# Expert outputs scattered to token order tile by tile, plain loads in the last stage, and three of its sums on GpSimd

## The chip, the cores and the metric

One core of a Trainium2 chip runs the whole program. The metric is device time in microseconds (us), the median of three runs. Five engines work side by side, each on its own queue of instructions and in its order: TensorE (PE in the profile, its weight loads PEld), VectorE (DVE), ScalarE (ACT), GpSimd (POOL) and SyncE (SP), which here only issues DMAs.

## The reference

The program is one transformer sandwich on 4096 tokens of width 128 (4 x 1024). After two attention blocks each token's row w goes through a mixture of experts: a gate gives 8 probabilities, the best 2 experts are chosen, and their two outputs are weighed and summed. A layer norm, a gain and a shift follow, then the residual w, a last layer norm and the residual x. The part that the change touches is:

```python
probs = softmax(xt @ gate_w + gate_b)
top_v, top_i = top_k(probs, 2)                  # 2 of 8 experts for each token
combine = sum(one_hot(top_i, 8) * top_v[..., None], axis=1)
out = 0
for e in range(8):
    h = gelu(xt @ W1[e] + b1[e]) @ W2[e] + b2[e]
    out = out + combine[:, e:e+1] * h
x = x + layernorm(out, ln2_g, ln2_b)            # x here is w
# outside:  x0 + layernorm(x)
```

The kernel computes only the two chosen experts of each token.

## The kernel before

The two attention blocks (`first_rows`, `attend`) take the first 1364 us or so. What follows is `sparse_tail`, in three stages. Tokens stand in 8 blocks of 512 (`NBLK`, four groups of 128 rows, `HQ`), and the rows for the experts in 23 tiles of 512 (`TILES`).

**Enter.** The last blocks of w are made, and the gate's choice. `positions` (L867) computes for each token and each of its two choices k the row of the DRAM tensor `xs` ("expert_rows") that it goes to. Each expert has a region of rows there. GpSimd scatters the rows of w (`kept_u`) with one indirect DMA for each group of 128 tokens and each k: 48 of them in `attend` (L753), the last 16 in the tail (L1639). SyncE fills each region's last tile up (L1274) and a spare stretch behind the regions (L1268), so that whole tiles can be read. `route_tiles` (L1461) finds which tile belongs to which expert, then, behind the signals `routed` and `bias_made`, where each token's two results will stand (`out_pos`, L1492 to L1499).

**Tile.** For tile t SyncE loads the rows (`x_tok`, L1296) and the expert's weights (L1301, L1289), two tiles deep. The steps of each engine are a list that every tile repeats (`TILE_STEPS`, L1111), where "x_lo+1" is a step of the next tile and "rows_out-2" of the tile two before:

```python
"pe": ("h0", "h1", "h2", "h3", "turn_x+1", "back-2", "y-1"),
"act": ("y_out-2", "gelu0", "gelu1", "hi0", "gelu2", "hi1", "gelu3", "x_hi+1", "hi2", "hi3"),
"dve": ("lo0", "lo1", "rows_out-2", "x_lo+1", "lo2", "lo3"),
```

TensorE turns the rows (`turn_x`, L1360), multiplies by W1 in four parts (`h0` to `h3`, three matmuls each, L233 to L235), by W2 (`y`), and turns the result back (`back`, L1380). Operands are split into a high and a low part: `x_hi` and `hi0` to `hi3` on ScalarE, `x_lo` (L1563) and `lo0` to `lo3` (L1568) on VectorE. `h0` waits for `x_lo` of its tile. `rows_out` (L1574) copies the finished rows from PSUM to `y_tok`, and SyncE stores them to the DRAM tensor `ys` ("expert_out") in tile order (`store_tile`, L1282). GpSimd has nothing to do in this stage after the `ln2_b` adds at its start (`add_shift`, L1623).

**Leave.** The last stage goes over the 8 blocks, with two buffers of each kind. The order on each engine is sorted by the block's number plus the figure in `LEAVE` (L1102). For each block GpSimd gathers the two result rows of every token from `ys` into `got` with 8 indirect DMAs (L1655). It starts only when all tiles are stored. `weigh` (ACT, L1430) scales the first, `mix` (DVE, L1579) adds the second scaled, `stats1`, `root1`, `scale1`, `norm1` are the layer norm, `gain` (L1594) and `add_w` (L1600) apply the gain and add w, `stats2` to `norm2` are the last norm, `out` (L1605) adds x, and SyncE stores the block (L1313). `gather` of block n waits for `mix` of block n-2 (the buffer).

## Time and profile before

| what | us |
|---|---|
| median of three runs (range) | 1697.12 (1696.23 to 1700.29) |
| the profiled execution's own time | 1696.06 |
| its span, first to last instruction | 1694.1 |
| first `x_tok` load of the tile stage issued, from the span's start | 1433.80 |
| last `rows_out` of the tile stage starts | 1590.99 |
| first gather of the leave stage starts | 1595.09 |

The span is what the trace shows; some 2 us lie around it. Times in the rows below count from the span's start. A row of the timeline gives start, duration, engine, line, operation and tiles, and in brackets the idle time of the engine ahead of it with what ended it. Starts that stand 0.08 before the end of the instruction ahead are the engine's own overlap.

### The profile page before, as it was taken

What the parts mean: (1) busy time and instruction counts of PE and PEld (TensorE: products, weight loads), DVE (VectorE), ACT (ScalarE), POOL (GpSimd) and SP (SyncE); (2) the same over time, 40 slices, a digit from 0 to 9 for tenths busy, and PEclk for the clock granted to TensorE, in tenths of its full rate; (3) what the DMA queues carried; (4) which work ended last, traced back from release to release, by engine and by line L of the source; (5) the groups of instructions that cost most, each with busy time, mean ns of one, the idle gap of its engine ahead of it and who ended that gap; (6) DMA issues with size and microseconds to landing.
All of it is one profiled execution on the core that took longest, in us unless ns stands there. A gap on an engine that the chain in (4) does not pass through costs nothing. (4 is left out here: it accounts for less than half of the span.)

```text
span 1694.1 us, 27483 instructions
## 1 busy us (share of the span) xinstructions
PE 1430.4 (84%) x9143; PEld 719.1 (42%) x9143; DVE 1293.1 (76%) x2665; ACT 1096.6 (65%) x2256; POOL 529.9 (31%) x597
## 2 busy tenths in 40 slices
PE   3389999989989999999999999999999841999500
PEld 3245555545545443434344333434344221788400
DVE  4378887877877988999999999999999123556355
ACT  4036676766666646777777687777777730899444
POOL 5114534524533421422032032214122405000274
PEclk9569999999999979999999999999999965999855
DMA  6402241321321213123221122212210123788422
GB/s 168 143 28 73 87 129 47 111 81 48 106 86 48 84 34 105 53 83 90 68 66 53 40 72 62 57 53 77 68 44 33 58 78 105 230 246 253 115 63 70
DMA packets 105821, 148.95 MB, mean 88 GB/s; under 512 B 13236, under 2 KB 63164, under 8 KB 105680
## 3 DMA queue, kind: packets, MB, share of 16 engines
q1 hardware_dynamic: 100348, 138.18, 27.8%
q0 software_dynamic: 4096, 8.40, 1.7%
q8 instruction: 73, 1.20, 0.3%
q10 hardware_dynamic: 1236, 0.62, 0.2%
q14 instruction: 68, 0.56, 0.1%
HBM read 78.70 MB, written 67.13 MB: 86 GB/s over the span
## 5 line engine op out<-in xcount | busy, mean ns | idle before, releaser
L474 ACT ACTIVATE at_probs<-at_b 128x512 f32<-128x512 f32 (+3 forms) x1792 | 865.6, 557 | 396.3 <-PE at_b L411 390.6
L593 DVE TENSOR_REDUCE at_mx<-at_a 128x1 f32<-128x512 f32 (+3 forms) x1664 | 992.2, 661 | 89.7 <-PE at_a L393 29.5
L411 PE MATMUL at_b<-fq,km 64*128 64x512 f32 (+3 forms) x1792 | 674.0, 442 | 16.8 <-ACT at_probs L474 13.2
L388 PE MATMUL at_a<-km,fq 64*128 64x512 f32 (+2 forms) x1664 | 551.5, 456 | 57.4 <-DMA fq<-rest 35.3
L411 PEld LDWEIGHTS at_b<-fq,km 64*128 64x128 f32 x1792 | 298.9, 188 | 403.9 <-ACT at_probs L474 341.2
L424 PE MATMUL at_pv<-at_probs,at_vst 128*32 128x512 f32 (+3 forms) x3584 | 443.3, 567 | 0.0
L388 PEld LDWEIGHTS at_a<-km,fq 64*128 64x128 f32 x1664 | 275.8, 193 | 151.7 <-DVE at_mx L593 90.1
L747 POOL TENSOR_SCALAR_AFFINE_SELECT at_probs<-at_probs 128x512 f32<-128x512 f32 x128 | 81.2, 634 | 299.0 <-ACT at_probs L474 298.5
L1655 POOL DMA_INDIRECT t_got<-expert_out,t_out_pos x64 | 62.9, 984 | 171.2 <-issue 170.9
L424 PEld LDWEIGHTS at_pv<-at_probs,at_vst 128*32 128x32 f32 x3584 | 71.3, 109 | 103.9 <-ACT at_probs L474 50.0
L393 PE MATMUL at_a<-half_mask,half_ident 64*128 64x128 bf16 (+1 forms) x768 | 111.2, 254 | 0.0
L1568 DVE TENSOR_TENSOR t_hid_lo<-t_hid,t_hid_hi 128x512 fp32r<-128x512 f32 x92 | 61.4, 688 | 60.4 <-ACT t_hid_hi L1421 60.4
L741 POOL COPY at_vst<-tokens 128x256 f32<-128x256 f32 x32 | 12.6, 394 | 173.7 <-PE at_pv L424 173.7
L1416 ACT ACTIVATE t_hid<-t_bank_h,t_bias 128x512 f32<-128x512 f32 x92 | 63.0, 687 | 2.7 <-PE t_bank_h L235 2.6
L753 POOL DMA_INDIRECT expert_rows<-kept_u,route_pos x48 | 46.7, 972 | 50.0 <-DVE route_pos L875 37.2
L393 PEld LDWEIGHTS at_a<-half_mask,half_ident 64*128 64x128 bf16 x768 | 44.0, 101 | 27.8 <-issue 18.5
L1421 ACT ACTIVATE t_hid_hi<-t_hid 128x512 fp32r<-128x512 f32 x92 | 55.4, 634 | 0.0
L641 POOL TENSOR_TENSOR at_rstd<-at_mean_var,pow_cols 128x4 f32<-128x4 f32 x26 | 5.2, 202 | 147.0 <-DVE at_mean_var L501 147.0
L1579 DVE SCALAR_TENSOR_TENSOR t_z<-t_got,route_weight,t_weighed 128x128 f32<-128x128 f32 x32 | 9.1, 347 | 46.8 <-ACT t_weighed L1430 46.8
L479 ACT ACTIVATE at_osb<-at_pv 128x512 f32<-128x512 f32 x64 | 39.4, 615 | 6.3 <-PE at_pv L424 2.0
L233 PE MATMUL t_bank_h<-t_x_t_hi,t_w 128*128 128x512 f32 x92 | 37.0, 402 | 3.2 <-issue 1.7
L641 POOL TENSOR_TENSOR at_turned_hi<-at_t,pow_cols 128x512 fp32r<-128x512 f32 x18 | 18.7, 1039 | 66.2 <-DVE at_t L532 66.2
(235 smaller groups left out, 1249.2 us busy)
## 6 DMA issues: line engine op xcount, KB each, us to landing
t_w<-w_parts SPq DMA_DIRECT2D x46, 512.0 KB, 4.5
sums<-at_osb SPq DMA_DIRECT2D x64, 256.0 KB, 2.0
fq<-query SPq DMA_DIRECT2D x128, 96.0 KB
km<-key SPq DMA_DIRECT2D x128, 96.0 KB
w_parts<-at_parts SPq DMA_DIRECT2D x16, 512.0 KB, 2.9
query<-at_q_hi SPq DMA_DIRECT2D x24, 256.0 KB, 3.1
key<-at_k_hi SPq DMA_DIRECT2D x24, 256.0 KB, 3.8
t_x_tok<-expert_rows SPq DMA_DIRECT2D x23, 256.0 KB, 4.7
```

Source lines behind the costliest of these rows:

```text
L388: mm = pe.matmul(scores, fq[g][rows_, qt * P:(qt + 1) * P], km[g][rows_, first:first + k, kh * HALF:kh * HALF + w], start=True, stop=not d ...
L393: mm = pe.matmul(scores[:, :, w - P:w], half_ident[rows_, i, :], half_mask[rows_, i, None, :].broadcast_to([PAIR, k, P]), start=False, sto ...
L411: pe.matmul(b_bank[k % B_BANKS][:, 0:w], km[g][rows_, j % 2, kt * P:(kt + 1) * P], fq[g][rows_, q0:q0 + w], start=True, stop=True).then_in ...
L424: mm = pe.matmul(pv_bank[HW * j:HW * (j + 1), HALF - w:HALF], vst[s % 2][:, kt, j, :], probs[n % PROBS][:, j, 0:w], start=(kt == 0), stop= ...
L474: act.activation(probs[t % PROBS][:, j, 0:w], b_bank[k % B_BANKS][:, 0:w], ACT.Exp).then_inc(exp_done, 1)
L593: dve.tensor_reduce(mx[:, kh, qt, heads[0]:heads[0] + k], bank_of(step)[:, 0:k * w].rearrange("p (k w) -> p k w", k=k), AX.X, ALU.max).the ...
L747: pool.affine_select(block_, block_, [[0, GH], [1, P]], ALU.is_ge, 0.0, base=0, channel_multiplier=-1).then_inc(masked, 1)
L753: pool.indirect_dma_start(out=xs[:, :], out_offset=bass.IndirectOffsetOnAxis(ap=routing["pos"][:, k, t:t + 1], axis=0), in_=kept_u[:, t, : ...
L1416: op = act.activation(hid[:, f, :], h_bank[f][:, :], ACT.Gelu, bias=bias[:, n, f:f + 1])
L1421: op = act.activation(hid_hi[i][:, f, :], hid[:, f, :], ACT.Identity)
L1568: op = dve.tensor_tensor(hid_lo[i][:, f, :], hid[:, f, :], hid_hi[i][:, f, :].bitcast(F32), ALU.subtract)
L1655: pool.indirect_dma_start(out=got[i][:, k, t, :], out_offset=None, in_=ys[:, :], in_offset=bass.IndirectOffsetOnAxis(ap=out_pos[:, k, n * ...
```

## The change

- A row that is scattered to `xs` is now 132 floats (`ROW`): the 128 of w, then a number (`NT*P` + token) and the `xs` row of the token's first choice. `kept_u` becomes a view of the wider `kept`. GpSimd sets the added columns at the start of `attend`; `positions` writes the second with one more copy.
- The fill rows come from a constant in DRAM (`filler`) in place of `x_rows`, with numbers past the tokens' own.
- In the tile stage VectorE has a new step, `dest`, between `rows_out` and `x_lo`. From the tile's two added columns and from the row numbers `at_rows` (made once in `route_tiles`) it finds where each row's result goes in `ys`: row `token` for a first choice, `NT*P + token` for a second.
- SyncE's `store_tile` is gone. GpSimd stores each tile with four indirect DMAs (`put_rows`), one for each 128 rows.
- In the leave stage the gathers are gone; SyncE loads each block's two parts with plain DMAs (`load_rows`). `gain`, `add_w` and `out` move from VectorE to GpSimd, with the same figures in `LEAVE`. The six operations for `out_pos` are gone.

```diff
+ROW = D + 4
 LEAVE = {
     "act": {"weigh": .39, "root1": .61, "norm1": .92, "root2": 2.22, "norm2": 2.46},
-    "dve": {"mix": .61, "stats1": .76, "scale1": .98, "gain": 1.42, "add_w": 1.83, "stats2": 2.19, "scale2": 2.59,
-            "out": 3.34},
-    "pool": {"gather": 0},
+    "dve": {"mix": .61, "stats1": .76, "scale1": .98, "stats2": 2.19, "scale2": 2.59},
+    "pool": {"gain": 1.42, "add_w": 1.83, "out": 3.34},
 }
...
-    "dve": ("lo0", "lo1", "rows_out-2", "x_lo+1", "lo2", "lo3"),
+    "dve": ("lo0", "lo1", "rows_out-2", "dest+1", "x_lo+1", "lo2", "lo3"),
+    "pool": ("put_rows-2",),
...
             pool.memset(routing["seen"][:, 0, :], 0.0).then_inc(init, 1)
+            pool.memset(kept[:, :, D + 1:ROW], 0.0).then_inc(init, 1)
+            pool.tensor_copy(kept[:, :, D:D + 1], ids[:, :, None]).then_inc(init, 1)
...
+    then(dve.tensor_copy(kept[:, at, D + 1:D + 2], R["pos_f"][:, 0, at].rearrange("p (t a) -> p t a", a=1)))
     return dve.tensor_copy(R["pos"][:, :, at], R["pos_f"][:, :, at])
...
-                sp.dma_start(xs[bass.ds(at, TILE), :].rearrange("(t p) d -> p t d", p=P),
-                             x_rows[:, 0:HQ, :]).then_inc(fill_put, 16)
+                sp.dma_start(xs[bass.ds(at, TILE), :], filler[e * TILE:(e + 1) * TILE, :]).then_inc(fill_put, 16)
...
                 after(sp, "tile", "pe", "turn_x", t - 2)
+                after(sp, "tile", "dve", "dest", t - 2)
                 sp.dma_start(x_tok[t % 2][:, :, :],
...
+            def load_rows(n):
+                after(sp, "leave", "dve", "mix", n - 2)
+                for k in range(2):
+                    sp.dma_start(got[n % 2][:, k, :, :],
+                                 ys[k * NT * P + n * TILE:k * NT * P + (n + 1) * TILE, :].rearrange("(t p) d -> p t d", p=P)
+                                 ).then_inc(gathered[n % 2], 16)
+
+            for s, last in zip(y_stored, (TILES + 1, TILES)):
+                sp.wait_ge(s, 16 * HQ * (last // 2))
+            load_rows(0)
+            load_rows(1)
+            for n in range(2, NBLK + 5):
+                if n < NBLK:
+                    load_rows(n)
+                if n >= 5:
+                    store_rows(n - 5)
...
                 dve.tensor_copy(route[:, TILES:2 * TILES], expert_f[:, :]).then_inc(routed, 1)
+                then(dve.tensor_tensor(at_rows[:, :, :], first_f[:, :, None].broadcast_to([P, TILES, HQ]),
+                                       col("lane", HQ)[:, None, :].broadcast_to([P, TILES, HQ]), ALU.add))
...
+                elif step == "dest":
+                    dve.wait_ge(x_landed[i], 16 * (n // 2 + 1))
+                    if n >= 4:
+                        dve.wait_ge(y_stored[i], 16 * HQ * (n // 2 - 1))
+                    then(dve.tensor_tensor(own[i][:, :], x_tok[i][:, :, D + 1], at_rows[:, n, :], ALU.is_equal))
+                    then(dve.scalar_tensor_tensor(own[i][:, :], own[i][:, :], -float(NT * P), x_tok[i][:, :, D],
+                                                  ALU.mult, ALU.add))
+                    op = dve.tensor_copy(out_row[n % 4][:, :], own[i][:, :])
                 elif step == "rows_out":
                     after(dve, "tile", "pe", "back", n)
                     if n >= 2:
-                        dve.wait_ge(y_stored[i], 16 * (n // 2))
+                        dve.wait_ge(y_stored[i], 16 * HQ * (n // 2))
...
-                elif step == "gather":
...
+                elif step == "put_rows":
+                    after(pool, "tile", "dve", "rows_out", n)
+                    passed()
+                    after(pool, "tile", "dve", "dest", n)
                     passed()
                     for t in range(HQ):
...
+                        pool.indirect_dma_start(out=ys[:, :],
+                                                out_offset=bass.IndirectOffsetOnAxis(ap=out_row[n % 4][:, t:t + 1], axis=0),
+                                                in_=y_tok[i][:, t, :], in_offset=None).then_inc(y_stored[i], 16)
+                elif step == "gain":
+                    after(pool, "leave", "act", "norm1", n)
+                    pool.tensor_tensor(z[i][:, :, :], z[i][:, :, :], row(rows["ln2_g"]), ALU.mult).then_inc(done["pool"], 1)
```

## Rows read from the trace of the kernel before

**Rows 1.** Busy time by stretch: us, then each engine, PEclk, DMA share, GB/s.
```profile
1455.40:1582.10 126.70, 126.70 (x643) 106.70 (x641) 75.67 (x121) 115.39 (x201) 0.00 (x0) 1.00 0.84 239
1595.09:1694.10 99.01, 0.00 (x0) 0.00 (x0) 47.15 (x216) 41.18 (x113) 62.94 (x64) 0.50 0.24 64
```
**Rows 2.** Groups by line in the leave stage: count, busy us, mean ns, idle before.
```profile
L1655 POOL DMA_INDIRECT t_got<-expert_out,t_out_pos x64 | 62.9, 984 | 171.2 <-issue 170.9 <-DVE t_z L1579 0.3
```
**Rows 3.** Timeline of the leave stage: blocks 0 and 1, then the end.
```profile
1606.48 1.28 ACT L1430 ACTIVATE t_weighed<-t_got,route_weight 128x128 f32<-128x128 f32 x4 [16.24 <-DMA t_got<-expert_out,t_out_pos]
...
1616.52 1.28 ACT L1430 ACTIVATE t_weighed<-t_got,route_weight 128x128 f32<-128x128 f32 x4 [3.85 <-DMA t_got<-expert_out,t_out_pos]
...
1620.78 0.17 DVE L1458 RECIPROCAL t_l_scale<-t_l_root 128x4 f32<-128x4 f32 x1
1620.98 0.16 DVE L1459 SCALAR_TENSOR_TENSOR t_l_shift<-t_l_mv,t_l_scale 128x4 f32<-128x4 f32 x1
...
1621.18 1.65 ACT L1435 ACTIVATE t_z<-t_z,t_l_shift,t_l_scale 128x128 f32<-128x128 f32 x4 [0.56 <-DVE t_l_shift L1459]
...
1622.73 0.28 ACT L1392 ACTIVATE t_l_root<-t_l_mv,pow_cols 128x4 f32<-128x4 f32 x1
...
1678.83 1.28 ACT L1430 ACTIVATE t_weighed<-t_got,route_weight 128x128 f32<-128x128 f32 x4 [4.21 <-DMA t_got<-expert_out,t_out_pos]
...
1690.65 0.69 DVE L1605 TENSOR_TENSOR t_z_out<-t_joined,x_rows 128x512 f32<-128x512 f32 x1 [1.71 <-ACT t_joined L1440]
```
**Rows 4.** Timeline of one tile in steady state: PE's `h0`, VectorE, PE's next `h0`.
```profile
1572.90 0.39 PE L233 MATMUL t_bank_h<-t_x_t_hi,t_w 128*128 128x512 f32 x1
...
1577.41 0.68 DVE L1574 COPY t_y_tok<-t_bank_o 128x512 f32<-128x512 f32 x1
...
1578.01 0.68 DVE L1563 TENSOR_TENSOR t_x_t_lo<-t_bank_x,t_x_t_hi 128x512 fp32r<-128x512 f32 x1
...
1579.23 0.39 PE L233 MATMUL t_bank_h<-t_x_t_hi,t_w 128*128 128x512 f32 x1
```
**Rows 5.** Timeline of the first tile: `x_lo`, and `h0` that waits for it.
```profile
1438.35 0.69 DVE L1563 TENSOR_TENSOR t_x_t_lo<-t_bank_x,t_x_t_hi 128x512 fp32r<-128x512 f32 x1 [19.17 <-ACT t_x_t_hi L1409]
1439.19 0.77 PE L233 MATMUL t_bank_h<-t_x_t_hi,t_w 128*128 128x512 f32 x1 [1.50 <-DVE t_x_t_lo L1563]
```
**Rows 6.** Timeline: the last three `rows_out` of the tile stage.
```profile
1583.74 0.68 DVE L1574 COPY t_y_tok<-t_bank_o 128x512 f32<-128x512 f32 x1
...
1586.80 0.69 DVE L1574 COPY t_y_tok<-t_bank_o 128x512 f32<-128x512 f32 x1 [1.17 <-PE t_bank_o L1380]
...
1590.99 0.69 DVE L1574 COPY t_y_tok<-t_bank_o 128x512 f32<-128x512 f32 x1 [3.50 <-PE t_bank_o L1380]
```
**Rows 7.** Timeline, GpSimd and VectorE beside each other in the routing.
```profile
1414.70 1.12 DVE L1487 TENSOR_TENSOR t_bias_parts<-t_one_hot,biases 128x920 f32<-128x920 f32 x1
1414.97 1.68 POOL L1639 DMA_INDIRECT expert_rows<-kept_u,route_pos  x1 [0.30 <-issue]
```
**Rows 8.** DMA issues by line: count, KB each, median us from issue to landing.
```profile
expert_out<-t_y_tok SPq DMA_DIRECT2D x23, 256.0 KB, 5.1
t_got<-expert_out,t_out_pos POOLq DMA_INDIRECT x64, 2.5
```
**Rows 9.** Chain that ended last, at the tile stage's start: start us, us, what.
```profile
1433.80 2.72 DMA t_x_tok<-expert_rows
```
**Rows 10.** Timeline of GpSimd in `attend`: the gain of another norm.
```profile
1274.95 1.28 POOL L641 TENSOR_TENSOR at_y<-at_y,ln_g 128x512 f32<-128x512 f32 x1 [0.18 <-POOL at_y L641]
```
**Rows 11.** Timeline near the start: GpSimd and VectorE beside each other.
```profile
19.40 1.89 POOL L1806 TENSOR_TENSOR fixed<-fixed,pow_cols 70x1024 fp32r<-70x1024 f32 x1
19.56 1.75 DVE L1043 SCALAR_TENSOR_TENSOR first_shift<-first_mean_var,first_scale 128x4 f32<-128x4 f32 x1
```
**Rows 12.** VectorE's first reduce in `attend`; then SyncE's waits (total, times, longest).
```profile
71.56 21.87 DVE L593 TENSOR_REDUCE at_mx<-at_a 128x2 f32<-128x256 f32 x40 [23.56 <-POOL at_vst L653]
...
SPq L1294 <- DMA expert_rows<-kept_u,route_pos: 5.5, 1, 5.5
```

More of the change, by code:

```diff
@@ L239, in attend @@
            half_mask, km, fq, x_rows, kept_u, wo, bo, wv, bv, wqk, bqk, rows, gate_w, gate_b, gw, tri, rank, table, pows, W1,
-           W2, w_parts, routing, xs):
+           W2, w_parts, routing, xs, kept, ids):
     steps = program()
@@ L579, in rows_step @@
                     after(dve, "rank", n)
-                    return positions(dve, then, R, table, bank_of(("rank", s, n)), k)
+                    return positions(dve, then, R, table, kept, bank_of(("rank", s, n)), k)
             for step in steps:
@@ L864, in count_chosen, with positions @@
     return op
-def positions(dve, then, R, table, ranks, b):
+def positions(dve, then, R, table, kept, ranks, b):
     at = slice(b * TB, (b + 1) * TB)
@@ L1169, in sparse_tail @@
         top, total, probs, seen, pos = R["top"], R["total"], R["probs"], R["seen"], R["pos"]
-        moved, before_all = sb("moved", [P, E]), sb("before_all", [P, 2, NT])
-        out_pos = sb("out_pos", [P, 2, NT], mybir.dt.uint32)
+        at_rows, own = sb("at_rows", [P, TILES, HQ]), two("own", [P, HQ])
+        out_row = [sb(f"out_row{i}", [P, HQ], mybir.dt.uint32) for i in range(4)]
         count, filled = sb("count", [P, E]), sb("filled", [P, E])
@@ L1207, in sparse_tail @@
                           + [("leave",) + s for s in block_order(LEAVE, who, range(NBLK))])
-        signals = {who: [s for s in l if s[1] not in ("scatter", "gather")] for who, l in order.items()}
+        signals = {who: [s for s in l if s[1] not in ("scatter", "put_rows")] for who, l in order.items()}
         number = {who: {s: i + 1 for i, s in enumerate(l)} for who, l in signals.items()}
@@ L1280, in _ @@
             firsts, experts = {}, {}
-            def store_tile(t):
-                after(sp, "tile", "dve", "rows_out", t)
-                sp.dma_start(ys[t * TILE:(t + 1) * TILE, :].rearrange("(t p) d -> p t d", p=P),
-                             y_tok[t % 2][:, :, :]).then_inc(y_stored[t % 2], 16)
             def load_w2(t):
@@ L1305, in _, with store_rows @@
                     load_w2(t - 1)
-                if t >= 4:
-                    store_tile(t - 4)
             load_w2(TILES - 1)
-            for t in range(TILES - 4, TILES):
-                store_tile(t)
-            for n in range(NBLK):
-                after(sp, "leave", "dve", "out", n)
+            def store_rows(n):
+                after(sp, "leave", "pool", "out", n)
                 sp.dma_start(out_v[:, n * HQ:(n + 1) * HQ, :], z_out[n % 2][:, :, :]).then_inc(stored[n % 2], 16)
+            def load_rows(n):
[13 more added lines that the diff above has]
+                    store_rows(n - 5)
             for s in stored:
@@ L1554, in _ @@
                     after(dve, "enter", "pe", "rank", n)
-                    op = positions(dve, then, R, table, y_bank, n // 2)
+                    op = positions(dve, then, R, table, kept, y_bank, n // 2)
                     if n == NBLK - 1:
@@ L1576, in _ @@
                     after(dve, "leave", "act", "weigh", n)
-                    after(dve, "leave", "dve", "add_w", n - 2)
+                    after(dve, "leave", "pool", "add_w", n - 2)
                     for t in range(HQ):
@@ L1583, in _ @@
                     k = int(step[-1]) - 1
-                    after(dve, "leave", "dve", ("mix", "add_w")[k], n)
+                    after(dve, "leave", ("dve", "pool")[k], ("mix", "add_w")[k], n)
                     after(dve, "leave", "dve", f"scale{k + 1}", n - 2)
@@ L1591, in _ @@
                     op = scale_shift(l_root[k][i], l_mv[k][i], l_scale[k][i], l_shift[k][i])
-                elif step == "gain":
-                    after(dve, "leave", "act", "norm1", n)
-                    op = dve.tensor_tensor(z[i][:, :, :], z[i][:, :, :], row(rows["ln2_g"]), ALU.mult)
-                elif step == "add_w":
-                    after(dve, "leave", "dve", "gain", n)
-                    if n == 0:
-                        dve.wait_ge(shifted, NBLK)
-                    after(dve, "leave", "dve", "out", n - 2)
-                    op = dve.tensor_tensor(joined[i][:, :, :], z[i][:, :, :], block_of(kept_u, n), ALU.add)
-                elif step == "out":
-                    after(dve, "leave", "act", "norm2", n)
-                    if n >= 2:
-                        dve.wait_ge(stored[i], 16 * (n // 2))
-                    op = dve.tensor_tensor(z_out[i][:, :, :], joined[i][:, :, :], block_of(x_rows, n), ALU.add)
                 op.then_inc(done["dve"], 1)
@@ L1652, in _ @@
                     passed()
                     for t in range(HQ):
-                        for k in range(2):
-                            pool.indirect_dma_start(out=got[i][:, k, t, :], out_offset=None, in_=ys[:, :],
-                                                    in_offset=bass.IndirectOffsetOnAxis(
-                                                        ap=out_pos[:, k, n * HQ + t:n * HQ + t + 1], axis=0)).then_inc(gathered[i], 16)
+                        pool.indirect_dma_start(out=ys[:, :],
[4 more added lines that the diff above has]
+                    pool.tensor_tensor(z[i][:, :, :], z[i][:, :, :], row(rows["ln2_g"]), ALU.mult).then_inc(done["pool"], 1)
+                elif step == "add_w":
+                    after(pool, "leave", "pool", "gain", n)
+                    passed()
+                    if n == 0:
+                        pool.wait_ge(shifted, NBLK)
+                        passed()
+                    after(pool, "leave", "pool", "out", n - 2)
+                    pool.tensor_tensor(joined[i][:, :, :], z[i][:, :, :], block_of(kept_u, n),
+                                       ALU.add).then_inc(done["pool"], 1)
+                elif step == "out":
+                    after(pool, "leave", "act", "norm2", n)
+                    passed()
+                    if n >= 2:
+                        pool.wait_ge(stored[i], 16 * (n // 2))
+                    pool.tensor_tensor(z_out[i][:, :, :], joined[i][:, :, :], block_of(x_rows, n),
+                                       ALU.add).then_inc(done["pool"], 1)
```

65 lines of the change are left out of this document (29 added, 36 removed).

## The prediction, made before the change was run

> **What bounds the kernel now.** I read the table of stages first. In the steady part of the tile stage [rows 1] TensorE is busy for 126.70 of 126.70 us at clock 1.00 while GpSimd is idle: the stage is TensorE's. In the leave stage TensorE does nothing and GpSimd is busy for 62.94 of 99.01 us, VectorE for 47.15, ScalarE for 41.18. The groups by line say what GpSimd does there: 64 gathers of 0.984 us, all the idle time before them being issue [rows 2]. With 0.30 us of issue ahead of each (the bracket in [rows 7]) a gather costs 1.28, eight of them 10.3. The timeline shows the same: `weigh` of block 0 starts at 1606.48 and of block 7 at 1678.83, 10.34 us a block [rows 3]. So the leave stage runs at the pace of the gathers, and the other engines wait for them.
>
> What would set the pace if the rows came at once? ScalarE's order puts `weigh` of the next block behind `norm1` of this one and `root2` of the one before. `weigh`, `mix`, `stats1`, `root1`, `scale1`, `norm1`, `root2` are therefore one serial loop, and the timeline has it once undisturbed: `weigh` of block 1 starts at 1616.52, `root2` of block 0 ends at 1622.73 + 0.28 = 1623.01 [rows 3]. The loop is 6.49 us long against 10.34.
>
> **The change part by part.**
>
> *Start.* VectorE's first reduce in `attend` was released by GpSimd's setting up [rows 12]. Two small GpSimd operations go ahead of that. A 128x4 operation is 0.16 us here and its follower starts 0.20 after it [rows 3], so +0.3 for two of them with GpSimd's hand-over; bounds 0 (absorbed later) and 0.6. `positions` grows by one small copy ahead of the scatter: +0.2, on the path once, in the tail. Together +0.5.
>
> *Fill and routing.* The fills become copies from DRAM to DRAM, which no row prices. Their cover: SyncE waited 5.5 us for the scatters after the fills had landed [rows 12], so each may take 5.5 us more for nothing. `at_rows` and the lost `out_pos` steps lie in time in which VectorE waits 19.17 us for the first tile [rows 5]. Nothing.
>
> *Tile stage, VectorE.* `dest` is three small dependent operations, and it stands in VectorE's queue ahead of `x_lo`, `lo2` and `lo3`; TensorE's `h0` waits for `x_lo`. In steady state `rows_out` starts at 1577.41 and `x_lo` at 1578.01 with no gap [rows 4], so all of `dest` pushes `x_lo`: three starts 0.20 apart, the follower overlapping 0.08 (the overlap in [rows 4]), 0.5 us. How much room is there? `x_lo` ends at 1578.69, `h0` starts at 1579.23: 0.54 us [rows 4]. When `h0` really waits, it starts at 1439.19 after an `x_lo` that ended at 1439.04, 0.15 behind it [rows 5]. The room is then 0.39 at most and 0.5 needs 0.1 more; I take 0.2, since TensorE's first matmul after a wait is longer (0.77 against 0.39, though part of that is the clock). The delay repeats: from one `h0` to the next `x_lo` leads a chain (`gelu`, `hi`, `lo1`, `rows_out`), so a late `h0` makes the next `x_lo` late by as much. With 20 tiles in which `rows_out` and `dest` stand together: +4 us. Bounds: 0 (the room suffices) and 0.6 a tile, 12 us (no room, and GpSimd's work holding one of the three).
>
> *Tile stage, GpSimd and SyncE.* A tile's four `put_rows` cost 4 x 1.28 = 5.1 us of GpSimd against a tile of 6.33 (1579.23 - 1572.90, [rows 4]): they fit, in time in which it was idle. The nearest row of an indirect DMA beside a VectorE operation with two inputs in SBUF is 1.68 long, not 0.98 [rows 7]; one such a tile makes 5.8, which still fits. The new wait of `rows_out` is for the rows of two tiles before: 0.69 copy, 5.1 issue and 5.1 landing (a direct store in this stage, [rows 8]) are 10.9 of the 12.66 there are, so it is not late. SyncE loses an issue and its new wait for `dest` is for a step of two tiles before. Weights are issued two tiles ahead. Nothing.
>
> *Drain.* The last three tiles end faster than GpSimd can issue: `rows_out` at 1583.74, 1586.80 and 1590.99 [rows 6]. From 1584.4 on, twelve DMAs 1.28 apart: the last starts 11 x 1.28 later, at 1598.5, and lands 2.5 later [rows 8], at 1601.0. Then SyncE's loads: the nearest is a 256 KB load of the tile stage's start, 2.72 from issue to landing [rows 9]; two in a row, I take 3.5 (bounds 2.7 and 5.1). `weigh` of block 0 starts at 1604.5; before it was 1606.48 [rows 3]. So nearly all that the early gathers would win here, the puts' backlog takes.
>
> *Leave stage, period.* The loads of block n wait for `mix` of n-2, nearly two periods ahead, and are not late. VectorE loses `gain`, `add_w`, `out`; GpSimd takes them at 1.28 us [rows 10] against 0.69 [rows 3], 3.84 a block, within any period. They are not in the loop. But they disturb it: a 128x4 operation on VectorE with two inputs in SBUF, started 0.16 after a GpSimd operation, took 1.75 us and ended with it [rows 11], where the same kind takes 0.16 [rows 3]. The loop has two places of that kind, the start of `mix` and the second operation of `scale1`. GpSimd is busy 3.84 of some 7 us, 55%, and a VectorE operation that meets it waits half of 1.28 on average: 2 x 0.55 x 0.64 = 0.7. Period 6.49 + 0.65 = 7.1. Bounds 6.4 (no meeting, and VectorE rid of `add_w` between `stats1` and `scale1`) and 7.7 (one full wait each time). The Trainium skill, page "SBUF — State Buffer", section "Who interferes with whom", has this as a rule that speaks against the change: a VectorE instruction with two SBUF inputs and a GpSimd instruction that reads SBUF exclude each other, the later one waiting in full. By that rule the period is the 7.1 above, without it 6.5. The trace agrees with it in the 1.75 us.
>
> *Leave stage, end.* From `weigh` of block 7 to the end of the span 1694.1 - 1678.83 = 15.3 us passed [rows 3]. The three sums are on this path: 3 x (1.28 - 0.69) = 1.8, and 0.2 for each hand-over to GpSimd (0.18 in [rows 10]): 17.7; bounds 17 and 19. Stores wait behind loads in SyncE's queue (block n's store behind block n+5's load, so behind `mix` of n+3); only `out` of n+2 needs them, a good period later, and behind the last three blocks' stores nothing queues. Nothing.
>
> *Sum.* 1604.5 + 7 x 7.1 + 17.7 = 1671.9; +4 in the tile stage, +0.5 at the start: a span of 1676.4. The profiled execution took 1.96 us more than its span (1696.06), and the median 1.06 more than that execution: **1679.5 us** for the median, 17.6 less than 1697.12.
>
> **The rivals.**
>
> *1. `dest` costs the tile stage more.* If the room is gone for another reason (GpSimd's issue holding `dest`'s operations, or `x_lo` already late) each tile loses 0.6 to 1.0 us, 12 to 20 in place of 4: 1688 to 1696. For it: 0.39 us of room is little, and the stage has no other slack. Against: VectorE operations beside GpSimd's indirect DMAs kept their length in the leave stage (0.17 and 0.16 in [rows 3], with gathers running).
>
> *2. No meeting between VectorE and GpSimd, and room for `dest`.* Period 6.4, no loss in the tile stage: 1679.5 - 4.9 - 4 = about 1670.
>
> *3. The puts become the bound: slower.* If each of the four puts is held as the 1.68 one was, a tile costs GpSimd 4 x 1.98 = 7.9 us; `rows_out` then waits for them, and 21 tiles lose 1.6 each: 33 in place of 4, 1709. It decides the sign from (17.6 + 4) / 21 = 1.0 us a tile on, 1.84 us for each DMA. For it: VectorE runs `lo0` to `lo3`, two SBUF inputs each, and DMA is at 0.84 of its share in this stage [rows 1], where the gathers ran at 0.24. Against: VectorE is busy 75.67 of 126.70 us [rows 1], and only a DMA that starts during one of four operations a tile is held.
>
> *4. It doesn't do what it says:* the plain loads take the place of the gathers as the bound. They would have to land later than two periods less `weigh` and `mix`, some 11 us after issue, which no 256 KB transfer here does [rows 8, 9]. Time as now. I give it 2%.
>
> **How the numbers follow.** About 0.3%, 5 us, is what a measurement of this kernel can tell from no change: faster is under 1692, slower over 1702. Forecast (1672 to 1686) 0.64. Rival 1, 0.15: 0.11 faster, 0.04 same. Rival 2, 0.10, faster. Rival 3, 0.09: 0.07 slower, 0.01 same, 0.01 faster. Rival 4, 0.02, same. Together faster 0.86, same 0.07, slower 0.07. The range takes in rival 2 and most of rival 1: 1668 to 1692.
>
> **What would show it.** In the changed profile: `h0` to `h0` 6.5 us in the tile stage and `dest` between `rows_out` and `x_lo` (6.33: the room sufficed; 7 and more: rival 1 or 3, told apart by whether VectorE waits at `rows_out` for GpSimd's rows). Four puts in under 6 us. The last put landing some 10 us after the last `rows_out`. `weigh` to `weigh` about 7.1, with `mix` or `scale1` operations of over 0.5 us beside GpSimd's sums; 6.4 says that they don't meet, 8 and more that something else entered the loop. What would make it wrong most: a wait in the tile stage, where each 0.1 us counts twenty times.

## The result, and the profile of the changed kernel

The changed kernel takes 1725.47 us (median of 8 runs, 1720.11 to 1727.87), the kernel before 1696.66 beside it (8 runs, 1695.12 to 1700.29). The ratio is 1.0162, with an interval of 1.0147 to 1.0177: slower by 1.6%, 29 us, where 1679.5, 17.6 us less, was predicted. The profiled execution has a span of 1726.9 us and a time of 1728.67.

A cut by stages says where the time went. The first two marks are ScalarE's first `x_hi` of the tile stage and `weigh` of block 0, the others `weigh` of block 7 and the end of the span, each read from the timeline:

| stage, us | before | after | difference |
|---|---|---|---|
| span's start to first `x_hi` | 1437.7 | 1436.5 | -1.2 |
| first `x_hi` to first `weigh` (tiles and drain) | 168.8 | 212.0 | +43.2 |
| `weigh` of block 0 to `weigh` of block 7 | 72.4 | 54.1 | -18.2 |
| `weigh` of block 7 to the end | 15.3 | 24.3 | +9.0 |

The block periods won 18.2 of the 22.7 us that they were to win. The tile stage lost 43.2 us, and the end 9.0. The windows of the changed kernel, 126 us of its tile stage and then six blocks of its leave stage (us, busy time of PE, PEld, DVE, ACT, POOL with counts, PEclk, DMA share, GB/s):

```profile
1453.80:1580.00 126.20, 108.59 (x483) 87.54 (x482) 64.20 (x135) 88.16 (x152) 57.88 (x59) 0.91 0.61 188
1654.60:1702.62 48.02, 0.00 (x0) 0.00 (x0) 39.29 (x142) 28.03 (x82) 22.11 (x18) 0.50 0.28 82
```

Against [rows 1] TensorE is no longer busy throughout: 108.6 of 126.2 us, with 483 instructions where there were 643 in nearly the same time, and its mean granted clock is 0.91 instead of 1.00. Something makes TensorE wait. The waits from 1400 us on name it (engine, line, what was waited for: us in total, times, longest):

```profile
PE t_bank_h L233 <- issue: 26.5, 11, 3.6
DVE t_own L1581 <- DMA expert_out<-t_y_tok,t_out_row: 25.2, 10, 3.7
```

`t_own` is the first instruction of `dest`. Ten times VectorE stands in front of it until the scattered rows of an earlier tile have landed, 25.2 us together. TensorE's 26.5 us at `h0`, which the profile puts down to issue, are the same time passed on: `x_lo` stands behind `dest` in VectorE's list, and `h0` waits for `x_lo`. The wait is the one in the diff, `if n >= 4: dve.wait_ge(y_stored[i], ...)`: there are four lists of destinations, so `dest` of tile n may write its list only when the scatters of tile n-4 are through with it. The timeline of two tiles of the changed kernel:

```profile
1541.10 0.69 DVE L1589 COPY t_y_tok<-t_bank_o 128x512 f32<-128x512 f32 x1
...
1542.67 0.96 POOL L1651 DMA_INDIRECT expert_out<-t_y_tok,t_out_row  x1 [5.14 <-DVE t_out_row L1584]
...
1546.46 0.96 POOL L1651 DMA_INDIRECT expert_out<-t_y_tok,t_out_row  x1 [0.30 <-issue]
...
1548.14 0.68 DVE L1589 COPY t_y_tok<-t_bank_o 128x512 f32<-128x512 f32 x1
...
1551.25 0.16 DVE L1581 TENSOR_TENSOR t_own<-t_x_tok,t_at_rows 128x4 f32<-128x4 f32 x1 [2.43 <-DMA expert_out<-t_y_tok,t_out_row]
...
1551.78 0.69 DVE L1570 TENSOR_TENSOR t_x_t_lo<-t_bank_x,t_x_t_hi 128x512 fp32r<-128x512 f32 x1
...
1552.57 0.47 PE L233 MATMUL t_bank_h<-t_x_t_hi,t_w 128*128 128x512 f32 x1 [2.43 <-issue]
...
1558.07 0.69 DVE L1589 COPY t_y_tok<-t_bank_o 128x512 f32<-128x512 f32 x1 [0.20 <-PE t_bank_o L1394]
...
1558.68 0.15 DVE L1581 TENSOR_TENSOR t_own<-t_x_tok,t_at_rows 128x4 f32<-128x4 f32 x1
```

`rows_out` copies a tile's rows at 1541.10. GpSimd's four scatters follow, the last issued at 1546.46, and at 1551.25 its rows have landed: 10.15 us after the copy began. `dest`, one place behind the next `rows_out`, was due at 1548.74 and starts at 1551.25. From there `x_lo`, `h0`, and the chain of the tile take 6.82 us to the next `rows_out`, at 1558.07, whose rows the `dest` after the next one waits for. So there is a loop over two tiles, `rows_out` to landed rows to `dest` to `rows_out`, 16.97 us long, where two tiles of before took 12.66 [rows 4]. The pair shown loses 4.3 us. From `rows_out` of tile 0 to that of tile 18 there are nine pairs with one such wait each: 155.4 us (1456.89 to 1612.31), where the kernel before took 114.0 (1457.04 to 1571.08), 17.3 a pair instead of 12.7. That is 41.4 us of the stage's 43.2; the tenth wait, of 1.0 us, stands in the last tiles. The `dest` between (1558.68) doesn't wait because the loop has made room for it.

Behind each wait there is a second loss. The same stretch in windows (columns as above):

```profile
1543.60:1549.80 6.20, 6.20 (x33) 5.15 (x31) 2.50 (x4) 5.77 (x10) 3.00 (x5) 1.00 0.80 232
1549.80:1552.57 2.77, 0.34 (x2) 0.03 (x1) 1.25 (x5) 0.69 (x1) 2.16 (x3) 1.00 0.48 160
1552.57:1557.00 4.43, 4.43 (x13) 3.37 (x14) 1.79 (x3) 2.96 (x5) 1.62 (x2) 0.61 0.59 177
1557.00:1560.40 3.40, 3.40 (x21) 2.94 (x19) 2.96 (x8) 2.35 (x5) 0.75 (x1) 1.00 0.45 154
```

After 2.43 us without a matmul the granted clock of the next 4.43 us is 0.61, mostly the lower of the two levels (1.2 GHz), and the 12 matmuls of `h0` to `h3` take those 4.43 us. In the tile before they took 2.72 (1543.63 to 1546.35). Behind the other eight of the nine waits it is the same: a granted clock of 0.50 to 0.63 over the 4.4 us that follow.

In the leave stage one block of the changed kernel looks like this (after a first one of 6.1 us blocks take 7.3 or 8.4 us here; this is one of the long ones):

```profile
1685.87 1.26 POOL L1656 TENSOR_TENSOR t_z<-t_z,ln_g 128x512 f32<-128x512 f32 x1 [3.97 <-ACT t_z L1449]
1685.89 1.26 ACT L1444 ACTIVATE t_weighed<-t_got,route_weight 128x128 f32<-128x128 f32 x4
...
1686.23 0.92 DVE L1473 SCALAR_TENSOR_TENSOR t_l_shift<-t_l_mv,t_l_scale 128x4 f32<-128x4 f32 x1
1687.18 3.24 DVE L1594 SCALAR_TENSOR_TENSOR t_z<-t_got,route_weight,t_weighed 128x128 f32<-128x128 f32 x4
...
1687.31 1.35 POOL L1664 TENSOR_TENSOR t_joined<-t_z,kept 128x512 f32<-128x512 f32 x1 [0.18 <-POOL t_z L1656]
1689.01 1.26 POOL L1671 TENSOR_TENSOR t_z_out<-t_joined,x_rows 128x512 f32<-128x512 f32 x1 [0.35 <-ACT t_joined L1454]
...
1694.25 1.26 ACT L1444 ACTIVATE t_weighed<-t_got,route_weight 128x128 f32<-128x128 f32 x4
```

The second operation of `scale2` takes 0.92 us, where an operation of this kind took 0.16 [rows 3], and ends as GpSimd's gain ends. `mix` takes 3.24 us and ends 0.15 behind GpSimd's last sum. Only `mix` is on the loop that sets the block's length: it starts 1.29 us behind `weigh` here as it does with the sums on VectorE (1638.49 to 1639.78, below), so the wait of `scale2` costs the block nothing, and `scale1`, which is on the loop, takes its 0.16 in every block. A block of 7.3 us has a shorter `mix`:

```profile
1671.54 2.15 DVE L1594 SCALAR_TENSOR_TENSOR t_z<-t_got,route_weight,t_weighed 128x128 f32<-128x128 f32 x4
```

The end of the changed kernel in the timeline, the last sum on GpSimd:

```profile
1716.51 1.26 POOL L1671 TENSOR_TENSOR t_z_out<-t_joined,x_rows 128x512 f32<-128x512 f32 x1 [2.22 <-ACT t_joined L1454]
```

And among SyncE's waits one at the program's end that was 0.2 us long in the kernel before:

```profile
SPq L1147 <- PEq L1147: 6.5, 1, 6.5
```

The span ends 9.1 us after the last sum (1717.77 to 1726.9); before, it ended 2.8 us after it (1691.34 to 1694.1, [rows 3]). The row names TensorE's queue, but what ends last is on GpSimd's: a DRAIN, an instruction that closes each engine's list. The view by line gives its duration in ns (least, median, most) and its first and last start:

```profile
L1147 POOLq DRAIN  x1: 10186/10186/10186, 1716.5 to 1716.5; - x1
```

It starts with the last sum and lasts to 1726.7. On the other engines it takes 1.7 us at most.

So there were three things to test: that the wait in `dest` makes the loss of the tile stage, that the sums on GpSimd cost what they cost in the leave stage, and whether the 6.5 us at the end come from GpSimd.

### The profile page after: what moved, and what is told of

It reads as the page before. It is cut to its first block and busy times, and to the rows that moved or that the text cites. A ratio compares the mean times of both kernels' runs of the same rounds, so it can differ in the third digit from the quotient of the medians.

```text
span 1726.9 us, 27655 instructions
## 1 busy us (share of the span) xinstructions
PE 1445.3 (84%) x9143; PEld 726.5 (42%) x9143; DVE 1308.6 (76%) x2709; ACT 1098.1 (64%) x2256; POOL 589.3 (34%) x651
## 5 line engine op out<-in xcount | busy, mean ns | idle before, releaser
L1651 POOL DMA_INDIRECT expert_out<-t_y_tok,t_out_row x92 | 91.6, 996 | 110.2 <-DVE t_out_row L1584 65.5
L743 POOL COPY at_vst<-tokens 128x256 f32<-128x256 f32 x32 | 12.6, 394 | 172.4 <-PE at_pv L424 172.4
L233 PE MATMUL t_bank_h<-t_x_t_hi,t_w 128*128 128x512 f32 x92 | 43.4, 472 | 28.9 <-issue 26.5
L755 POOL DMA_INDIRECT expert_rows<-kept,route_pos x48 | 46.6, 972 | 50.7 <-DVE route_pos L878 37.8
L235 PE MATMUL t_bank_h<-t_x_t_hi,t_w 128*128 128x512 f32 x92 | 43.2, 470 | 0.0
L234 PE MATMUL t_bank_h<-t_x_t_lo,t_w 128*128 128x512 f32 x92 | 43.1, 468 | 0.0
```

The lines of the kernel that those rows point to most:

```text
L233: pe.matmul(out, a[0], b[0], start=start, stop=False)
L234: pe.matmul(out, a[0], b[1], start=False, stop=False)
L235: return pe.matmul(out, a[1], b[0], start=False, stop=stop)
L1651: pool.indirect_dma_start(out=ys[:, :], out_offset=bass.IndirectOffsetOnAxis(ap=out_row[n % 4][:, t:t + 1], axis=0), in_=y_tok[i][:, t, :] ...
```

## Experiments

The letters in the quoted expectations name theories, and each says what its theory claims. Stage times below are cut at the marks of the table above.

### Eight lists instead of four

```
-        out_row = [sb(f"out_row{i}", [P, HQ], mybir.dt.uint32) for i in range(4)]
+        out_row = [sb(f"out_row{i}", [P, HQ], mybir.dt.uint32) for i in range(8)]
...
-                    if n >= 4:
-                        dve.wait_ge(y_stored[i], 16 * HQ * (n // 2 - 1))
+                    if n >= 8:
+                        dve.wait_ge(y_stored[i], 16 * HQ * (n // 2 - 3))
...
-                    op = dve.tensor_copy(out_row[n % 4][:, :], own[i][:, :])
+                    op = dve.tensor_copy(out_row[n % 8][:, :], own[i][:, :])
```

The list that the scatters read is `out_row[n % 8]` as well. `dest` still waits, but for the scatters of eight tiles back.

> The change with eight lists out_row in place of four; dest of tile n then waits for the rows of tile n-8 to have landed, not n-4. Nothing else differs. Theory A (the wait of dest for the rows of four tiles before costs the tile stage twice: 10 waits of some 2.5 us, and after each TensorE runs some 4 us at the lower clock): the waits vanish, two tiles take 12.7 to 13.1 us in place of 16.9, and the time falls by 10 x 3.8 to 4.2, to 1684 to 1690 us. Theory B (GpSimd's issue of the puts, or its meeting VectorE's operations, is the bound of the stage): the lists change nothing, 1718 to 1726. Theory C (dest costs by its place ahead of x_lo): the waits vanish, but a tile still takes 7 us or more, 1698 to 1705.

Measured: 1690.22 us (1688.27 to 1692.65), ratio to the kernel before 0.9966 [0.9952, 0.998]. That is 35 us less than the changed kernel, by more buffers for 128x4 numbers alone. The tile stage takes 171.6 us instead of 212.0; no wait of `t_own` for scattered rows is left, and TensorE is busy throughout at clock 1.00. The window is that of the changed kernel above:

```profile
1453.80:1580.00 126.20, 126.20 (x624) 102.60 (x623) 81.24 (x174) 113.14 (x196) 71.42 (x75) 1.00 0.78 242
```

The scatters run as before (the same 92 of them, four a tile). Neither their number nor their share of the DMA engines was the trouble.

### Four lists, the three sums back on VectorE

```
     "dve": {"mix": .61, "stats1": .76, "scale1": .98, "gain": 1.42, "add_w": 1.83, "stats2": 2.19, "scale2": 2.59,
             "out": 3.34},
```

with the three steps' code moved back to VectorE and nothing else changed.

> The change with gain, add_w and out back on VectorE, the figures of LEAVE as before the change; the scatter to token order stays, with its four lists. Theory A (in the leave stage mix and the second operation of scale1 stand still while GpSimd's sums run: mix 2.15 to 3.23 us, not 1.14): the period from weigh to weigh falls from 7.73 to the loop's 6.5, and the end after the last weigh loses 2 us: 7 x 1.2 + 2 = 10 us less, 1713 to 1717, tile stage as in the change. Theory D (the three sums on VectorE load it, so that the loop gets as long as on GpSimd): period 7.5 or more, 1722 to 1728.

Measured: 1708.99 us (1707.31 to 1712.81), ratio 1.0071 [1.0054, 1.0088]: 16.5 us less than the changed kernel. The tile stage is as slow as in the changed kernel (211.2 us). The seven block periods take 44.4 us instead of 54.1, and the tail 15.5 instead of 24.3. Taking work off VectorE had made its stage longer. The time is 4 us below the range of Theory A: the tail wins 8.8 us, where 2 were expected. The operation that the expectation takes for the second of `scale1` is that of `scale2`.

### Eight lists and the sums on VectorE

Both edits together, on the changed kernel.

> Both at once: eight lists, and the three sums on VectorE. Theory A for both: the two gains add up, 1684 to 1690 less 10: 1673 to 1680 us, faster than the kernel before by about 1.2%. If the two meet in one place, or if the drain of the puts takes what the tile stage wins, over 1682.

Measured: 1668.45 us (1667.99 to 1670.67), ratio 0.9839 [0.9823, 0.9856], below the expected 1673 to 1680, again by the tail. This is the gain that the scatters to token order hold: 28 us. Tile stage 171.0, block periods 44.4 (6.35 us each), tail 15.2. Beside the eight lists with the sums on GpSimd, 1690.22, the sums cost 21.8 us. The same two operations of VectorE as in the block shown above, in this kernel:

```profile
1639.24 0.16 DVE L1473 SCALAR_TENSOR_TENSOR t_l_shift<-t_l_mv,t_l_scale 128x4 f32<-128x4 f32 x1
1639.78 1.14 DVE L1594 SCALAR_TENSOR_TENSOR t_z<-t_got,route_weight,t_weighed 128x128 f32<-128x128 f32 x4 [0.38 <-ACT t_weighed L1444]
```

0.16 and 1.14 us, where they were 0.92 and 3.24 beside GpSimd's sums.

### dest behind lo3, with eight lists and the sums on VectorE

```
-    "dve": ("lo0", "lo1", "rows_out-2", "dest+1", "x_lo+1", "lo2", "lo3"),
+    "dve": ("lo0", "lo1", "rows_out-2", "x_lo+1", "lo2", "lo3", "dest+1"),
```

> The kernel of both (eight lists, sums on VectorE) with dest moved behind lo3 in VectorE's list of a tile, where VectorE idles some 2 us in each tile. It prices dest's place ahead of x_lo. By the prediction's step (0.5 us of work against 0.39 of room, 0.2 us a tile) the tile period falls from 6.5 to 6.33 and the time by 3 to 5 us against the kernel of both. If the room suffices: no difference, within 1 us.

Measured: 1667.03 us (1664.59 to 1668.01), ratio 0.9822 [0.9806, 0.9839]. By the medians that is 1.4 us less than with `dest` ahead of `x_lo`, and the ranges just meet; the tile stage alone is 2.9 us shorter (168.1 against 171.0), just under the expected 3 to 5. That is more than the spread: four kernels of this document with eight lists and `dest` ahead of `x_lo` have tile stages of 171.0 to 171.6 us, the three with `dest` behind `lo3` 167.8 to 169.4. This is the price of the three small operations by themselves, without any wait: 2.9 over 20 tiles, 0.15 us a tile.

### dest behind lo3, the rest as in the changed kernel

The same one-line edit on the changed kernel: four lists, sums on GpSimd.

> The changed kernel (four lists, sums on GpSimd) with one name moved: dest stands behind lo3 instead of ahead of x_lo in VectorE's list. Theory A (the loss is the wait in dest for the scatter four tiles back, standing ahead of x_lo): the wait falls due 1.9 us later, and what stands behind it is then lo0 of the next tile, which had 2.3 us of idle time ahead of it; TensorE never waits for it, and the tile stage is as with eight lists: 1686 to 1692 us. Theory C (the scatters themselves, by their share of GpSimd or of the DMA engines, hold the tiles): the order of VectorE doesn't matter, 1720 to 1728 us. Something between, 1695 to 1715, if the wait is longer in its new place than the idle time there.

Measured: 1686.08 us (1684.53 to 1687.08), ratio 0.9944 [0.9927, 0.996]. One name moved in a list takes 39 us off. The tile stage takes 169.4 us instead of 212.0; 2.9 of the difference is the price of the three operations, above. The wait hasn't gone, as the row of the waits shows:

```profile
DVE t_own L1581 <- DMA expert_out<-t_y_tok,t_out_row: 21.8, 18, 1.6
```

But in the window of the tile stage TensorE is busy throughout:

```profile
1453.80:1580.00 126.20, 126.20 (x639) 106.15 (x638) 85.20 (x177) 114.70 (x200) 77.09 (x77) 1.00 0.81 244
```

VectorE's timeline over two turns of this kernel:

```profile
1539.58 0.68 DVE L1589 COPY t_y_tok<-t_bank_o 128x512 f32<-128x512 f32 x1
...
1543.42 0.16 DVE L1581 TENSOR_TENSOR t_own<-t_x_tok,t_at_rows 128x4 f32<-128x4 f32 x1 [1.37 <-DMA expert_out<-t_y_tok,t_out_row]
...
1544.21 0.69 DVE L1575 TENSOR_TENSOR t_hid_lo<-t_hid,t_hid_hi 128x512 fp32r<-128x512 f32 x1 [0.16 <-ACT t_hid_hi L1435]
1545.31 0.69 DVE L1575 TENSOR_TENSOR t_hid_lo<-t_hid,t_hid_hi 128x512 fp32r<-128x512 f32 x1 [0.40 <-ACT t_hid_hi L1435]
1545.92 0.68 DVE L1589 COPY t_y_tok<-t_bank_o 128x512 f32<-128x512 f32 x1
...
1549.34 0.16 DVE L1581 TENSOR_TENSOR t_own<-t_x_tok,t_at_rows 128x4 f32<-128x4 f32 x1 [0.94 <-DMA expert_out<-t_y_tok,t_out_row]
```

VectorE waits for the scattered rows for 21.8 us in this kernel and for 25.2 in the changed one, and here none of it reaches TensorE. What stands behind `dest` now is `lo0` of the next tile, which has to wait for ScalarE's `hi0` in any case (0.16 is what is left of that wait). The rows of 1539.58 are there at 1549.34, 9.8 us later, and from `dest` to the next `rows_out` it is 2.5 us (1543.42 to 1545.92), not 6.8: the loop has 9.8 + 2.5 = 12.3 us, within the 12.66 of two tiles.

### One late instruction on GpSimd

To eight lists with the sums on VectorE one instruction is added, for which nobody waits:

```
+            after(pool, "leave", "dve", "out", NBLK - 1)
+            pool.memset(mark[:, :], 0.0).then_inc(inner["pool"], 1)
```

> Eight lists and the sums on VectorE, and one GpSimd instruction more: a memset of 128x4 that waits for the last sum of the last block; nobody waits for it. Theory E (the program's end comes some 8 us behind GpSimd's last work, whatever that is, so that sums on GpSimd cost 6.5 us at the end): span + 6, 1673 to 1677 us. Otherwise (the 6.5 us belong to the sums or to the last store) 1667 to 1670 us.

Measured: 1676.95 us (1675.99 to 1678.7), ratio 0.9891 [0.9874, 0.9907].

### The same instruction, early

The same with `"out", 0`: behind the first block's sum.

> The same with the memset behind the sum of the first block, some 38 us ahead of the end. Theory E: hidden, 1667 to 1670 us. If any GpSimd work behind the scatters puts the end off, 1673 to 1677 us.

Measured: 1668.6 us (1666.87 to 1670.49), ratio 0.984 [0.9824, 0.9856]. The two kernels differ in the moment of one memset of 0.10 us, and in time by 8.35 us. The late kernel's memset in the timeline:

```profile
1667.73 0.10 POOL L1669 MEMSET t_mark<- 128x4 f32 x1 [62.20 <-DVE t_z_out L1620]
```

SyncE's wait at its program's end:

```profile
SPq L1147 <- PEq L1147: 6.7, 1, 6.7
```

The early kernel's memset:

```profile
1627.95 0.10 POOL L1669 MEMSET t_mark<- 128x4 f32 x1 [24.08 <-DVE t_z_out L1620]
```

And the wait at the end of that one:

```profile
SPq L1147 <- PEq L1147: 0.2, 1, 0.2
```

The late kernel's span ends at 1677.0, 9.2 us after its memset; the early one's at 1668.7, 41 us after. From `weigh` of block 7 to the end the late one takes 21.8 us and the early one 15.2: of the 8.3 us between the two spans 6.6 are at the end. Of the other 1.7 us 1.3 lie ahead of the first tile, where the two kernels are the same. The DRAIN on GpSimd's queue, first of the late kernel, then of the early one:

```profile
L1147 POOLq DRAIN  x1: 9019/9019/9019, 1667.7 to 1667.7; - x1
...
L1147 POOLq DRAIN  x1: 9019/9019/9019, 1627.9 to 1627.9; - x1
```

It takes 9.0 us in both. In the late kernel it ends at 1676.7, with the program; in the early one at 1636.9, where nothing waits for it. So a kernel whose last sum is on GpSimd pays for the DRAIN behind it in the open. Why it takes so long these runs don't show.

### The sums on GpSimd in the kernel before

The kernel before, with its gathers; the three sums alone are moved.

> The kernel before, with its gathers, and only the three sums moved to GpSimd. By rows of before GpSimd has 8 gathers (10.0 us) a block and gets 3 sums of 1.3 us more, so a block takes 14 us instead of 10.3, the last stage 7 x 3.7 = 26 us longer, and the end 6 us later: 1722 to 1735 us. If GpSimd's sums ran beside its gathers' issue: 1700 to 1710 us.

Measured: 1720.26 us (1716.02 to 1721.15), ratio 1.014 [1.0123, 1.0157]: 25 us more than before. GpSimd's list now holds eight gathers and three sums for a block; the last two gathers of one block in GpSimd's timeline, then two of the sums, without a gap:

```profile
1666.16 0.94 POOL L1640 DMA_INDIRECT t_got<-expert_out,t_out_pos  x1 [0.30 <-issue]
1667.41 0.94 POOL L1640 DMA_INDIRECT t_got<-expert_out,t_out_pos  x1 [0.30 <-issue]
1668.38 1.27 POOL L1660 TENSOR_TENSOR t_z_out<-t_joined,x_rows 128x512 f32<-128x512 f32 x1
1669.59 1.27 POOL L1645 TENSOR_TENSOR t_z<-t_z,ln_g 128x512 f32<-128x512 f32 x1
```

The seven periods take 90.5 us (72.4 before), the later ones 13.8 each, and the tail 21.8. The expected range began 2 us too high, since the first three periods were shorter (10.1, 12.6 and 12.7 us). The second part of the change needs the first, and with it still loses.

### Both small mends

Four lists, `dest` behind `lo3`, the three sums on VectorE.

> The changed kernel with both mends in their smallest form: four lists kept, dest behind lo3, the three sums on VectorE. The two effects are of different stages and should add: dest last took 39 us from the changed kernel, the sums on VectorE 16.5 to 21.8, so 1664 to 1670 us, as with eight lists and dest last (1667). If four lists still cost something that GpSimd's sums had hidden, 1670 to 1680.

Measured: 1666.39 us (1664.12 to 1670.61), ratio 0.9828 [0.9801, 0.9855]. The two effects add, and four lists are enough when the wait for them stands where it is free. Like the version with eight lists (1667.03, not told apart from it), this is faster than the kernel before by 1.7% and, by the medians, than the changed kernel by 3.4%.

### TensorE kept busy through the wait

```
                     if f == 0:
                         pe.wait_ge(w1_landed[i], 16 * (n // 2 + 1))
+                        if n >= 4 and n % 2 == 0:
+                            after(pe, "tile", "act", "x_hi", n)
+                            after(pe, "tile", "act", "gelu0", n - 1)
+                            for k in range(10):
+                                pe.matmul(h_bank[0][:, :], w1[i][:, 0, 0:P], x_t[0][i][:, :], start=True, stop=True)
                         after(pe, "tile", "dve", "x_lo", n)
```

> The changed kernel, with ten matmuls without use (128x512, 0.23 us each when TensorE runs through) put ahead of h0's wait for x_lo in the even tiles from 4 on, where the trace has TensorE idle for 2.4 us; h0 overwrites their bank. They should keep the granted clock up through the wait. Theory F (of the 4.3 us that a pair of tiles loses 1.7 are the lower clock behind the wait: 12 matmuls in 4.4 us instead of 2.7): ten waits win 17 us, 1705 to 1711 us. Theory G (the pair's length is a loop: rows_out to landed rows 10.15 us, dest to the next rows_out 6.8, together 16.95, in which the clock has at most the 0.4 by which dest to rows_out is 6.82 in a waiting tile and 6.44 in another): at most 4 us, 1720 to 1726 us; the loop decides, and a higher clock only lengthens the wait.

Measured: 1712.54 us (1711.41 to 1715.14), ratio 1.0106 [1.0078, 1.0135]: 13 us less than the changed kernel, by a hundred matmuls more. It is between the two expectations and in neither. The window of the tile stage of this kernel:

```profile
1453.80:1580.00 126.20, 123.63 (x598) 100.18 (x598) 68.02 (x144) 93.80 (x163) 63.45 (x64) 1.00 0.67 208
```

VectorE's wait in `dest`:

```profile
DVE t_own L1586 <- DMA expert_out<-t_y_tok,t_out_row: 24.1, 10, 2.9
```

The timeline from one waiting tile to the next (the ten matmuls stand at L1383):

```profile
1542.86 2.43 PE L1383 MATMUL t_bank_h<-t_x_t_hi,t_w 128*128 128x512 f32 x10
...
1544.48 0.16 DVE L1586 TENSOR_TENSOR t_own<-t_x_tok,t_at_rows 128x4 f32<-128x4 f32 x1 [2.77 <-DMA expert_out<-t_y_tok,t_out_row]
...
1550.39 0.69 DVE L1594 COPY t_y_tok<-t_bank_o 128x512 f32<-128x512 f32 x1
...
1560.40 0.16 DVE L1586 TENSOR_TENSOR t_own<-t_x_tok,t_at_rows 128x4 f32<-128x4 f32 x1 [2.85 <-DMA expert_out<-t_y_tok,t_out_row]
...
1566.26 0.69 DVE L1594 COPY t_y_tok<-t_bank_o 128x512 f32<-128x512 f32 x1
```

The granted clock stays at 1.00. The waits hardly get shorter (24.1 us, ten times), and the pair's length is again the loop: 10.01 from `rows_out` to the landed rows (1550.39 to 1560.40) and 5.86 from `dest` to the next `rows_out` (to 1566.26), 15.87. So the loop was the right form, and its size for the clock was wrong: I had given the clock the 0.4 us between a waiting and another tile of the changed kernel, but both were longer than the 5.9 of a tile with TensorE at full clock.

Over the nine pairs from tile 0 to tile 18 (1457.01 to 1597.89) a pair takes 15.7 us, 9.8 to the landed rows and 5.9 on to `rows_out`, where the changed kernel has 17.3, 10.3 and 7.0. Of the 4.6 us that a pair loses in the changed kernel 3.0 are left with the clock held, the loss by the wait itself. The other 1.6 go: 1.1 between `dest` and `rows_out`, where the slower matmuls are, and 0.5 before the rows have landed, for which these runs show no cause. The whole tile stage takes 198.1 us, 13.8 less than in the changed kernel, which is nearer to Theory F's 17 than to Theory G's 4.

## Why the prediction was wrong

**The step that failed** is the wait in the tile stage. The part on GpSimd and SyncE goes through the new waits: `rows_out` for the rows of two tiles before, not late; SyncE for `dest`, not late; "Nothing". `dest` itself is priced there as three operations and 0.2 us. That it has a wait of its own, for the scatters of four tiles back, which stands in the diff, was never costed. The list of what queues behind it (`x_lo`, `lo2`, `lo3`, and TensorE's `h0`) was there, for the 0.5 us of its operations.

The numbers were there too. The prediction has 0.69 + 5.1 + 5.1 = 10.9 us from `rows_out` to the landed rows, and compares them with the two tiles that `rows_out` has. `dest` of tile n+1 stands in tile n's turn and needs the rows that `rows_out` copied one turn earlier: one tile and 0.6 us, 6.9, are all it has. Carried around, from `dest` to the next `rows_out` it is 6.33 - 0.6 = 5.7 us [rows 4], so the loop has 10.9 + 5.7 = 16.6 us for two tiles of 12.66, and ten pairs lose 3.9 each: 39 us. Eight lists and the moved `dest` showed that this wait in this place made the loss: 35 and 39 us go with the one and the other. Measured over nine pairs were 10.3 to landing and 7.0 to `rows_out`, 9.8 and 5.9 with the clock held: 3.0 a pair for the wait, and 1.6 more that go when the lower clock behind each wait goes, for which the prediction had no term.

**Against the sum.** The predicted span was 1676.4, that of the profiled execution 1726.9. The 50.5 us between are: tile stage and drain +41.2 (212.0, where 168.8 + 4 - 2 = 170.8 was in the sum), block periods +4.4 (54.1 against 49.7), tail +6.6 (24.3 against 17.7), start -1.7.

- *Start.* +0.5 predicted. VectorE's first reduce starts at 72.13 instead of 71.56 [rows 12], so 0.57 there. The first `x_hi` is 1.2 earlier all the same; over kernels that are alike up to that point it lies between 1434.7 and 1440.0, so that half a microsecond can't be seen in it.
- *dest without its wait.* 0.2 us a tile predicted, 0.15 measured (`dest` behind `lo3` against ahead of `x_lo`, both with eight lists). Right.
- *The scatters on GpSimd.* 5.1 to 5.8 us a tile predicted, in a tile of 6.33. Measured 1.00 on average and 0.30 of issue, 5.2. Right, and rival 3's mechanism, scatters held by VectorE with the wait at `rows_out`, did not come about: VectorE waited there once, for 4.1 us, in the last tile.
- *Drain.* 13.5 us predicted from the last `rows_out` to `weigh`, 13.6 measured (1634.86 to 1648.50). Right, and in its parts: 7.8 us to the last scatter, 2.2 to its landing and 3.6 to `weigh`, where 7.5, 2.5 and 3.5 were predicted.
- *Block period.* Without the sums' disturbance 6.49 predicted, 6.39 measured (sums on VectorE, a steady block). The disturbance was mis-sized: 0.65 predicted (its own product gives 0.70), between 0.9 and 2.0 measured, as blocks take 7.28 or 8.37 us. Two meetings a block of half a sum each were counted, at `mix` and at `scale1`. `scale1` met none: the small operation that GpSimd held is that of `scale2`, off the loop. But `mix` is four operations and not one place. It took 1.0 us longer in the short blocks and 2.1 in the long ones, and with it the block. The Trainium skill, page "SBUF — State Buffer", section "Who interferes with whom", says that the exclusion lasts for a whole instruction and goes by which was issued first. `mix`, four instructions in a row, can by that lose to GpSimd between each and the next. The trace agrees with it: 3.24 us, where four operations without GpSimd take 1.14. No run here sets that rule against another cause.
- *What the sums were worth.* The prediction says that the three sums are not in the loop that sets the period. By that alone their move could win next to nothing in the leave stage (0.1 us a block by its lower bound), only disturb it. This was not followed through: with the sums on VectorE the period is 6.39, and the last stage gets its whole 28 us.
- *Tail.* The sums on the path were priced at 2.4 us, and 2.6 were measured (13.89 instead of 11.82 from `weigh` to the last sum, and that 0.57 longer). The 6.4 us at the end were not thought of. In the kernel before GpSimd's DRAIN ends at 1683.8, 10.3 us ahead of the span's end, so it cost nothing there and stands in no row.

Rival 3 had the stage and the sign, at 9%, and 1709; rival 1 had the stage and the engine. The wait that came was in neither.

## What to carry to other kernels

For each wait that a change adds, write down what frees it, how long that takes from the step that feeds it, and how many turns of the loop lie between; if the loop through the wait is longer than the turns that it spans, every turn pays, and the place of the wait in the engine's list decides who pays. Waits of nearly the same sum, 25.2 and 21.8 us, cost some 40 us ahead of `x_lo` and nothing behind `lo3`. Work moved to an idle engine gains nothing if it wasn't on the loop that sets the pace, and it may hold the engine that is.

## What the runs showed of the hardware that was not expected

- GpSimd's closing DRAIN took 10.2 us from the start of a last sum (changed kernel, eight lists), 9.0 from a memset of 0.10 us, late or early, and 7.9 from the last sum in the kernel before with the sums moved. Where it ended last, the program ended 9.1 to 9.2 us after GpSimd's last instruction, and 6.8 in the last of these kernels. With GpSimd idle for the last 40 us the end came 2.8 us after the last sum on VectorE. Work on GpSimd in the last microseconds so cost 6.4 to 6.6 us of the span, and 4 in the last of these kernels.
- After waits of 2.0 to 3.6 us TensorE's granted clock was 0.50 to 0.63 over the next 4.4 us, though in the wait shown and in the tile before it the clock was 1.00. Matmuls without use in the wait held it at 1.00 and made the kernel 13 us faster. The Trainium skill, page "TensorE: Matmul & The Clock Gate", section "HAM oscillation — how this bites in real kernels", tells of loops in which the wait of each step lets the clock fall, so that each next step begins at the lower one. These rows agree: nine of the ten waits were followed by the lower level for most of 4.4 us.
- The rows of an indirect DMA that scatters 128 rows to DRAM landed 3.8 us after issue (median of the 92 in the changed kernel), where the gathers of before took 2.5 [rows 8]. From the start of a tile's last scatter to the release of `dest` it was 4.8 us (1546.46 to 1551.25).
